# The feed-forward kernel's rounding to fp8 spread over three engines and nine slots

### What does this kernel compute?

```python
x = x + jnp.tanh(g_xattn[0]) * xattn(layernorm(x), ctx, Wq, Wk, Wv, W_proj, b_proj)
x = x + jnp.tanh(g_ffn[0]) * ffn(layernorm(x), kernel, input_scale, kernel_scale, bias)

# xattn, for each of 32 batches and 16 heads of 64 (256 tokens, 512 features):
scores = einsum('bhtd,bhsd->bhts', q, k) * 64 ** -0.5         # causal mask
thresh = top_k(scores, 25)[0][..., -1:]                       # 25 largest of each row are kept
att = softmax(where(scores >= thresh, scores, -inf))
out = (att @ v) @ W_proj + b_proj

# ffn:
x_q = (x.astype(float32) / s_in).astype(float8_e4m3fn)
k_q = (kernel.astype(float32) / s_k).astype(float8_e4m3fn)    # kernel: 512x512 bf16, once for all batches
y = dot(x_q, k_q) * (s_in * s_k)
```

### Which lines change?

The four steps of the rounding of a quarter go to four places in nine slots. ScalarE divides by the scale at the end of slots 0, 2, 4 and 6 of iteration 1 (into the buffer of dense, seen as f32); VectorE makes the step of the fp8 grid at the head of slots 1, 3, 5 and 7; GpSimd adds the step in the same odd slots and subtracts it in slots 2, 4, 6 and in slot 0 of iteration 2, while ScalarE makes exponentials. TensorE's wait ahead of iteration 2 is taken out; it waits for the four rounded quarters at the first product that reads w_ffn, in slot 6 of iteration 2.

```diff
--- before.py
+++ after.py
@@ -188,6 +188,9 @@
         w_out_raw = ffn_in[:].bitcast(F32)
         dense = sb("dense", [P, TT, E], BF16)
 
+        kern_quot = dense[:].rearrange("p t e -> p (t e)").bitcast(F32)
+        kern_step = [quot[:, 0, :], w_out_raw[:, 1, :]]
+
         ident, ident16 = sb("ident", [P, P]), sb("ident16", [P, P], BF16)
 
 
@@ -221,6 +224,8 @@
         w_loaded = [sem(f"w_loaded{i}") for i in range(6)]
         w_high, w_split = sem("w_high"), sem("w_split")
         x_loaded, c_loaded, res_loaded, stored = sem("x_loaded"), sem("c_loaded"), sem("res_loaded"), sem("stored")
+        kern_scaled, kern_grid, kern_sum, kern_rounded = (sem("kern_scaled"), sem("kern_grid"), sem("kern_sum"),
+                                                          sem("kern_rounded"))
         consts_done, gates_done, scales_done = sem("consts_done"), sem("gates_done"), sem("scales_done")
         vec_steps, pool_steps = sem("vec_steps"), sem("pool_steps")
 
@@ -531,6 +536,8 @@
 
             def ffn(it, t):
                 bank = general(it, ("fm", t))
+                if it == 2 and t == 0:
+                    pe.wait_ge(kern_rounded, EC)
                 pe.wait_ge(g_free, g_count(it, ("ft",)))
                 for c in range(EC):
                     last = nc.tensor.matmul(bank[:], rounded_t[:, t, c, :], w_ffn[:, c, :],
@@ -594,7 +601,7 @@
                     if p == 5 and has_batch(it, -2):
                         turn_ffn(it)
 
-            iterations(pe, body, BATCH + 2, lambda: pe.wait_ge(scales_done, 3))
+            iterations(pe, body, BATCH + 2)
 
 
         @block.scalar
@@ -755,6 +762,15 @@
                     if p == 6:
                         empty_ffn(it, 0)
                         empty_ffn(it, 1)
+
+            def scale_kernel(c):
+                if c == 0:
+                    act.wait_ge(kern_loaded, 16)
+                else:
+                    act.wait_ge(kern_rounded, c)
+                kern16 = grid[:].bitcast(BF16).rearrange("p t e -> p (t e)")
+                nc.scalar.activation(kern_quot, kern16[:, c * E:(c + 1) * E], ACT.Copy,
+                                     scale=scale_inv[:, 1:2]).then_inc(kern_scaled, 1)
 
             def body(it, parity):
                 first_bank[0] = g_first(it, parity)
@@ -787,6 +803,8 @@
                         empty(it, ("ft",), copy_to(ffn_in[:, 1]), dt=BF16)
                     if p % 2 == 0 and has_unit(it, p - 2):
                         copy_turned(it, p, 2)
+                    if it == 1 and p % 2 == 0:
+                        scale_kernel(p // 2)
 
             iterations(act, body, BATCH + 2)
 
@@ -879,20 +897,12 @@
                     nc.vector.tensor_tensor(group_of(w_lo[name], g), by_chunk(stage[n % STAGES]),
                                             group_of(w_hi[name], g).bitcast(F32), ALU.subtract).then_inc(w_split, 1)
 
-            def round_kernel(c):
-
-                if c == 0:
-                    dve.wait_ge(kern_loaded, 16)
-                q, g = quot[:, 0, :], quot[:, 1, :]
-                kern16 = grid[:].bitcast(BF16).rearrange("p t e -> p (t e)")
-                n = step(nc.vector.tensor_scalar(q, kern16[:, c * E:(c + 1) * E], scale_inv[:, 1:2], None, ALU.mult))
-                dve.wait_ge(vec_steps, n)
-                n = step(to_grid(g, q))
-                dve.wait_ge(vec_steps, n)
-                n = step(nc.vector.tensor_tensor(q, q, g, ALU.add))
-                dve.wait_ge(vec_steps, n)
-                n = step(nc.vector.tensor_tensor(w_ffn[:, c, :], q, g, ALU.subtract))
-                dve.wait_ge(vec_steps, n)
+            def kernel_grid(c):
+
+                dve.wait_ge(kern_scaled, c + 1)
+                if c == 2:
+                    dve.wait_ge(w_out_split, PAIRS)
+                to_grid(kern_step[c // 2], kern_quot).then_inc(kern_grid, 1)
 
             def low_w_out(pair):
                 b = pair % 2
@@ -916,6 +926,8 @@
             def body(it, parity):
                 for p in range(PAIRS):
                     low_chunks(slot_chunks(it, p))
+                    if it == 1 and p % 2 == 1:
+                        kernel_grid(p // 2)
                     if p == 0 and has_batch(it, 1):
                         dve.wait_ge(x_loaded, 16 * (it + 2))
                         statistics(0, x_in, stats_done)
@@ -938,10 +950,6 @@
                         thresholds(it, p)
                     elif has_unit(it, p - 1):
                         inverse(it, p, 1)
-                    if static(it) and it == 1 and p < EC:
-                        round_kernel(p)
-                if static(it) and it == 1:
-                    dve.sem_inc(scales_done, 1)
                 if has_batch(it, -2):
                     for t in range(TT):
                         dve.wait_ge(dense_done, TT * (it - 2) + t + 1)
@@ -1096,8 +1104,21 @@
                 nc.gpsimd.tensor_tensor(dense[:, t, :], dense[:, t, :], bias_rows[:], ALU.add).then_inc(dense_done, 1)
 
 
+            def add_kernel_grid(c):
+                pool.wait_ge(kern_grid, c + 1)
+                nc.gpsimd.tensor_tensor(kern_quot, kern_quot, kern_step[c // 2], ALU.add).then_inc(kern_sum, 1)
+
+            def round_kernel(c):
+                pool.wait_ge(kern_sum, c + 1)
+                nc.gpsimd.tensor_tensor(w_ffn[:, c, :], kern_quot, kern_step[c // 2], ALU.subtract
+                                        ).then_inc(kern_rounded, 1)
+
             def while_exponentials(it, parity, p):
 
+                if it == 1 and p % 2 == 1:
+                    add_kernel_grid(p // 2)
+                if PAIRS < PAIRS * it + p <= 2 * PAIRS and p % 2 == 0:
+                    round_kernel((p - 1) // 2 % EC)
                 if p == 0 and has_batch(it, 1):
                     x_factors(it + 1)
                 if p == 3 and has_batch(it, -2):
```

### What does the profiler show before the change?

How to read it: one execution, slowest core, us unless ns; L and a number is a source line. 1 busy time by engine, 2 the same in 40 slices (tenths; PEclk the granted TensorE clock), 3 DMA queues, 4 the chain that set the end, 5 groups by cost and what they waited for, 6 DMA issues and landing times.

```text
span 2289.0 us, 69881 instructions
## 1 busy us (share of the span) xinstructions
PE 2206.5 (96%) x23521; PEld 1901.3 (83%) x23552; DVE 1980.2 (87%) x10284; ACT 1674.2 (73%) x5174; POOL 1741.4 (76%) x2640
## 2 busy tenths in 40 slices
PE   7989999999999999999999999999999999999994
PEld 6778888888888888888888888888888888888873
DVE  6998888889888889888889888889888889888882
ACT  5766777777777777777777777777777777777772
POOL 3666778787778787778787778787778877778865
PEclk9999999999999999999999999999999999999996
DMA  4322223223223223222223223223222223222222
GB/s 155 121 84 75 94 86 101 85 94 103 94 86 101 85 94 103 94 89 98 85 93 103 94 90 98 87 91 103 93 95 93 91 88 103 93 94 94 81 79 74
DMA packets 80916, 215.13 MB, mean 94 GB/s; under 512 B 7088, under 2 KB 13872, under 8 KB 80560
## 3 DMA queue, kind: packets, MB, share of 16 engines
q10 hardware_dynamic: 35712, 130.04, 17.4%
q1 hardware_dynamic: 44848, 80.62, 10.6%
HBM read 189.66 MB, written 20.97 MB: 92 GB/s over the span
## 4 chain that ended last, share of the span: by engine, by line
PE 83%; ACT 6%; DVE 5%; POOL 3%; issue 2%; ACTq 0%; DMA 0%; another core or an unknown queue 0%; POOLq 0%; SPq 0%; DVEq 0%
PE ps_g L381 32%; PE ps_g L406 15%; PE ps_y L518 13%; PE ps_s L457 6%; PE ps_x L497 6%; PE ps_t L471 4%; PE ps_g L414 3%; ACT prob L655 2%; PE ps_g L536 2%; PE ps_x L478 2%; DVE rest L843 2%; DVE top L835 2%; ACT ffn_in L606 1%; ACT v_half L606 1%; ACT prob_t L665 1%
## 5 line engine op out<-in xcount | busy, mean ns | idle before, releaser
L973 POOL TENSOR_SCALAR prob<-prob,row_inv 128x256 f32<-128x256 f32 (+7 forms) x1024 | 433.4, 443 | 472.5 <-DVE row_inv L819 472.5
L835 DVE MAX8 top<-rest 128x8 f32<-128x256 f32 (+6 forms) x2688 | 689.9, 312 | 0.0
L843 DVE MATCH_REPLACE8 rest<-top,rest 128x256 f32<-128x256 f32 (+6 forms) x1792 | 535.4, 310 | 0.0
L655 ACT ACTIVATE prob<-prob,max_bias 128x256 f32<-128x256 f32 (+7 forms) x1024 | 414.3, 414 | 81.8 <-POOL prob L1018 81.7
L1018 POOL TENSOR_TENSOR prob<-scores,prob 128x288 f32<-128x288 f32 (+2 forms) x512 | 432.2, 866 | 2.1 <-ACT prob L644 1.9
L518 PE MATMUL ps_y<-w_out,head_hi 128*128 128x512 f32 x1024 | 389.9, 422 | 10.7 <-POOL head_lo L1007 4.8
L644 ACT ACTIVATE prob<-scores,thr_bias 128x256 f32<-128x256 f32 (+7 forms) x1024 | 347.4, 433 | 25.4 <-DVE thr_bias L849 25.4
L835 DVE MAX8 top<-scores 128x8 f32<-128x256 f32 (+7 forms) x1024 | 241.4, 298 | 133.7 <-ACT scores L632 133.6
L381 PE MATMUL ps_g<-xt_hi,wq_hi 128*128 128x256 f32 x1024 | 313.5, 306 | 0.0
L381 PE MATMUL ps_g<-ct_hi,wk_hi 128*128 128x256 f32 x1024 | 290.5, 284 | 3.0 <-DVE wk_lo L879 3.0
L381 PE MATMUL ps_g<-ct_hi,wk_lo 128*128 128x256 f32 x1024 | 290.6, 284 | 0.0
(11 more groups left out here) (116 smaller groups left out, 5660.8 us busy)
## 6 DMA issues: line engine op xcount, KB each, us to landing
w_out<-w_out_kept ACTq DMA_DIRECT2D x248, 512.0 KB, 3.4
x_in<-in_x SPq DMA_DIRECT2D x32, 512.0 KB, 3.8
res<-in_x SPq DMA_DIRECT2D x32, 512.0 KB, 3.7
out<-res SPq DMA_DIRECT2D x32, 512.0 KB, 2.8
x_in<-in_ctx SPq DMA_DIRECT2D x31, 512.0 KB, 4.0
w_out_kept<-w_out SPq DMA_DIRECT2D x8, 512.0 KB, 3.3
ffn_in<-in_L_xattn_W_proj SPq DMA_DIRECT2D x8, 256.0 KB, 4.0
res<-in_L_xattn_Wq SPq DMA_DIRECT2D x3, 512.0 KB, 5.7
```

The lines of the kernel that those rows point to most:

```text
L655: nc.scalar.activation(at, at, ACT.Exp, bias=max_bias[:, b, n:n + 1], scale=SCALE, accum_out=row_sum[:, b, n:n + 1]).then_inc(exp_done, 1)
L835: found[j] = step(nc.vector.max(top[:, b, n, 8 * r:8 * r + 8], found_in(r, j)))
L843: found[j] = step(nc.vector.match_replace(rest[:, R_AT[j]:R_AT[j] + WIDTH[j]], top[:, b, n, 8 * r:8 * r + 8], found_in(r, j), REMOVED))
L973: return nc.gpsimd.tensor_scalar(out_, in_, a, b, ALU.mult, ALU.mult)
```

### How long did it take before?

| | before |
|---|---|
| time, median of 3 runs | 2291.1 us (2290.53 to 2292.04) |
| the profiled execution, its own time | 2291.13 us |
| its span | 2289.0 us |
| TensorE matmul, busy | 2206.5 us (96%) |
| VectorE, busy | 1980.2 us (87%) |
| GpSimd, busy | 1741.4 us (76%) |
| ScalarE, busy | 1674.2 us (73%) |
| chain that ended last | PE 83%; ACT 6%; DVE 5%; POOL 3%; issue 2% |

### Did it help?

Change in run time: -0.59%.

| | before | after |
|---|---|---|
| time, median of 3 runs | 2291.1 us | 2277.7 us (2277.21 to 2278.07) |
| ratio to before, with its 95% interval | | 0.9941 (0.9918 to 0.9963) |
| the profiled execution, its own time | 2291.13 us | 2277.21 us |
| its span | 2289.0 us | 2274.9 us |
| first weight load for a product that reads w_ffn, from the span's start | 234.42 us | 222.34 us |

A forecast was written before the change was run, and what follows sets the result against it. TensorE bounds from iteration 2 on, so iteration 1 gains all reach the end: 3.1 + 7.8 us idle and 3.9 us clock are 14.8 us, less 2.5 gives 12 us, so 2279 us, range 2274 to 2285.

The forecast's parts named there:

- What bounds and where: From iteration 2 on TensorE bounds, working 67.55 of 68 us; the change acts in iteration 1, about 95 to 176 us.
- VectorE's 12.6 us of rounding: Iteration 1: after each of the first four pairs' thresholds VectorE rounds one quarter of the kernel, four times 3.15 us.
- VectorE's debt: It reaches TensorE as a late iteration 2: VectorE's thresholds at 173.58 us lead straight to TensorE's first product at 175.66 us.
- 3.1 + 7.8 us of TensorE's idle time: Two stretches of iteration 1 where TensorE sits idle, 11.00 - 7.86 and 35.00 - 27.18 us, counted as to be had.
- 3.9 us of lowered clock: Second idle stretch of iteration 1: granted clock 0.89 instead of 1.00, 35 x 0.11 us, counted as to be had.
- 2.5 us kept back for stalls behind GpSimd: Taken off the 14.8 us for slots 5 and 6, where GpSimd already splits x and the context.
- VectorE keeps pace: VectorE keeps two grid operations, about 1 us, every second slot: some 8 us a slot of work against TensorE's 8.5.
- ScalarE's step: ScalarE gets four scalings of about 0.5 us each (VectorE's took 0.48) and has room.
- GpSimd has slack: GpSimd, busy 53.49 of 68 us in a steady iteration, gets eight operations of 1.24 us size, one to a slot.
- The strongest way to a slower end: GpSimd becomes iteration 1's chain, 9.9 us all exposed, TensorE regains no idle time: 2301 us; chance of slower 0.03.

### Why was the prediction right, and where its terms were off?

**What bounds and where.** The forecast was that TensorE bounds every steady iteration, so that time regained in iteration 1 all reaches the end. It does: TensorE is busy 67.55 of 68 us in a steady iteration before and after, the first weight load for a product that reads the rounded kernel comes 12.1 us earlier, and the whole kernel is 13.4 us faster. The 1.3 us between lie within the spread of the rest of the kernel, 2045.5 to 2048.4 us over the six traces. Besides TensorE's wait, GpSimd's last subtraction, at 174.09 us, also falls into iteration 2, which the forecast did not count; no wait of TensorE for it is seen.

**The main cause.** VectorE's 12.6 us of rounding, put between the thresholds of four slots, made its results late, and TensorE stood for 12.4 us in iteration 1 and at the start of iteration 2; after the change it stood for 4.8 us, 4.4 us of them in one stall, and with the rounding left out altogether for 2.1 us. Of the 12.1 us gained at the first weight load for w_ffn, 7.6 us are idle time and some 3.7 us clock. The change has two parts, and each brings about half. With the rounding alone spread over the three engines and TensorE's wait kept, the kernel gained 6.9 us (2283.2 against 2290.05 us). With the wait alone moved and VectorE still rounding, it gained 5.1 us (2284.9 us). Both gave 12.4 us against the same 2290.05 us, and 13.4 us against the three runs before that were timed with them. The forecast put them down as one thing, VectorE's debt that reaches TensorE at the start of iteration 2, and that step was too narrow. The traces show the wait there as 3.0 of the 12.4 us, and the other 9.4 us as waits inside iteration 1 for probabilities, for w_out (the weights of the output projection, whose low part VectorE makes) and for turned rows.

**The sum.** The forecast added 3.1 + 7.8 us of TensorE's idle time from 130 to 176 us and 3.9 us of lowered clock, and took off 2.5 us kept back for stalls behind GpSimd: 12 us, 2279 us; measured 2277.7 us. The terms were off in both directions. The sum left out 11.00 - 9.65 = 1.35 us of idle time between 119 and 130 us and 1.4 us of clock between 176 and 244 us (0.98 there), so some 17.5 us were to be had. And what stayed behind was not 2.5 us but 4.85 us of idle time and 35 x 0.05 = 1.75 us of clock, 6.6 us. The two errors nearly cancelled, so it is in part luck that the sum came so close.

**VectorE keeps pace.** The forecast gave VectorE, left with two grid operations in every second slot, some 8 us a slot against TensorE's 8.5 us. This was only half so. TensorE is full from 98 to 141 us after the change, but VectorE's thresholds of slots 1 to 5 start (142.99 - 107.23) / 4 = 8.9 us apart. VectorE starts three of the four quarters by waiting 1.0 to 1.1 us for ScalarE's scaling, a wait that the forecast did not have; the chain that ends the last stall runs from such a scaling through VectorE's thresholds to GpSimd. ScalarE's step was also mis-sized: it was put at 0.5 us, after VectorE's 0.48 us for the same tile, and ScalarE took 0.722 to 0.730 us. The Trainium skill, in "ScalarE: Activation LUTs", section "Rules for kernel authors", budgets about 0.3 us for an activation with a per-partition bias and 0.83 ns for each element; for 512 elements that is an estimate of 0.73 us, and the trace, with a per-partition scale, agrees with it.

**GpSimd has slack, but not in slots 5 and 6.** The forecast gave GpSimd eight operations of 1.24 us and kept 2.5 us back for stalls in these two slots, where it also splits x and the context. That held in kind, and it is where the one stall of 4.4 us is. GpSimd runs without a pause from 142.2 us to TensorE's start at 153.8 us, and an added operation of 1.27 us lies in that stretch; with it left out, the stall fell from 4.40 to 3.17 us. With the rounding left out altogether the stall was 1.36 us, 3.0 us shorter, and the first weight load for w_ffn came another 5.0 us earlier: 3.0 us of stall and 1.75 us of clock make 4.75 us of it, and the two traces are 0.7 us apart ahead of the rounding already. In that run GpSimd began its work for this wait 2.6 us sooner and was spared the 1.27 us, 3.9 us in all, while TensorE got there 0.9 us sooner too: that leaves the 3.0 us. Which part of the 2.6 us is ScalarE's, VectorE's or the difference between two traces was not tried.

**The strongest way to a slower end**, GpSimd's eight operations all exposed and 2301 us, did not come: of the eight, only the one in slot 5 was seen to lengthen a wait of TensorE.

### What carries over to other kernels?

A wait that is stated too early can cost twice: the stall itself, here 2.95 us, and the slower clock behind it, here 1.7 us. Price it apart from the work that it waits for, since taking one away leaves the other; here each alone gave about half. When work is spread over idle engines, what decides is not their mean slack but the one slot in which the engine's results are due next, and a handover in the middle of an in-order engine's program is a wait of its own.

### What did the runs show of the hardware?

TensorE's clock has two levels, 1.2 and 2.4 GHz, and a granted clock between 0.5 and 1 is a mean over a stretch with both. The kernel after ran at a lower clock in the stretch in which its stall of 4.40 us ended, at 153.78 us, and in the next:

```profile
151.00:156.00 5.00, 2.21 (x8) 1.66 (x9) 5.00 (x30) 1.21 (x4) 4.91 (x9) 0.82 0.01 2
156.00:161.00 5.00, 5.00 (x59) 4.00 (x58) 1.03 (x6) 2.61 (x11) 4.81 (x5) 0.84 0.02 3
```

That is 5 x 0.18 + 5 x 0.16 = 1.7 us lost on top of 4.4 us. The stall of 1.36 us in the run without rounding left it at 1.00 in every stretch up to 244 us, while before the change the stretch behind a stall of 2.88 us showed 0.66. The Trainium skill, in "TensorE: Matmul & The Clock Gate", section "What's actually happening", says that the gate follows how busy the array has been lately; these traces agree. So shortening a stall can bring back more than its length: leaving the rounding out took 3.0 us off the stall, and the 1.75 us of clock came back with it.

But what a stall costs in clock differed from trace to trace. At about 81 us, where TensorE runs the same program in all six kernels, it stood for 1.88 or 1.89 us in each, and from 80 to 98 us the granted clock was 0.91 in four traces and 1.00 in two (without the rounding, and with the wait alone moved). First the kernel before, then the one with the wait alone moved:

```profile
80.00:98.00 18.00, 16.45 (x176) 14.02 (x177) 15.47 (x81) 12.81 (x44) 11.55 (x20) 0.91 0.35 119
80.00:98.00 18.00, 16.38 (x188) 14.61 (x189) 15.39 (x80) 13.79 (x47) 11.55 (x20) 1.00 0.36 118
```

That is 18 x 0.09 = 1.6 us, nearly as much as the 1.75 us above. A microsecond or two of clock in a single trace is therefore no firm price of a stall.
